# First stage of a convolution, attention and Fourier kernel: weights turned in several steps, squares three steps behind the seeds, nine chunks of q held back

## The edit

The queue of SyncE loads pieces of x up to 2 ahead of all weights but q's and k's, which are turned first; the other eleven come behind piece 3 and are turned in three groups at steps 6, 9 and 18. The prepared products move to step 26 and their use behind VectorE's loop. ScalarE's lags go from 9, 8, 7 (scale and shift, normalise, square) to 7, 6, 5, while the seed keeps its lag of 2. q is made in the steps for chunks 0 to 22; seven chunks are made at and behind the end of the steps, mixed with the last two chunks of k and context, and two in the second stage.

```diff
--- before.py
+++ after.py
@@ -243,8 +243,8 @@
         junk = 5
         center_tap = 7
         def seeds(n): return (32, 34)[n % 2]
-        first_held, early_held = 25, 4
-        def xf(t): return 18 + t % 2 if t < first_held else (32, 33, 29, 31, 15, 18, 19)[t - first_held]
+        first_held, tail_held, early_held = 23, 4, 7
+        def xf(t): return 18 + t % 2 if t < first_held + 2 else (29, 31, 15, 32, 33, 34, 35)[t - first_held - 2]
         def k_t(t): return 20 + t % 2
         def parts(n): return (22, 24, 0, 2)[n % 4]
         def part(t): return parts(t // 2) + t % 2
@@ -333,6 +333,9 @@
         def pair(slot):
             return ring[:, slot:slot + 2, :].rearrange("p s n -> p (s n)")
 
+        def quad(slot):
+            return ring[:, slot:slot + 4, :].rearrange("p s n -> p (s n)").rearrange("p (r n) -> p r n", n=W)
+
         def eight(slot):
             return pair(slot).rearrange("p (r n) -> p r n", n=W)
 
@@ -384,6 +387,7 @@
             return ap.rearrange("p (r n) -> p r n", r=4)
 
 
+        early_loads = sem("early_loads")
         loads = sem("loads")
         small_loads = sem("small_loads")
         dve_ready = sem("dve_ready")
@@ -468,6 +472,9 @@
         small_chain = sem("small_chain")
         weights_set = sem("weights_set")
         weights_chain = sem("weights_chain")
+        weights_turned = sem("weights_turned")
+        lows_set = sem("lows_set")
+        prepared_taken = sem("prepared_taken")
         gram_chain = sem("gram_chain")
         ksum_done = sem("ksum_done")
 
@@ -542,10 +549,12 @@
 
         block = ctx.enter_context(nc.Block())
         pieces_ahead = 8
-        n_setup, n_small = 1 + len(WEIGHTS), len(VECTORS) - 1 + 4
+        early_weights, group = 2, 4
+        n_setup, n_small = 1 + len(WEIGHTS) - early_weights, len(VECTORS) - 1 + 4
 
         nat = plane_b[:, H - len(WEIGHTS):H, :]
-        turned_weights = bank[:, 3:7, :].rearrange("p a (k n) -> p (a k) n", n=128)
+        turned_early = bank[:, 3, :].rearrange("p (k n) -> p k n", n=128)
+        turned_group = bank[:, 7, :].rearrange("p (k n) -> p k n", n=128)
 
         @block.sync
         def _(sp):
@@ -561,14 +570,17 @@
             load_rows(slice(0, ROWS + 1), x_first)
             load_rows(slice(ROWS + 1, PIECE + 1), x_in[0])
             sp.dma_start(squares[:, 0:2, :], squares_d[:, 0:2, :]).then_inc(squares_in, 16)
+            for i in range(early_weights):
+                sp.dma_start(nat[:, i, :], w[WEIGHTS[i]]).then_inc(early_loads, 16)
             load_piece(1)
-            sp.wait_ge(x_in[1], 16)
-            for i, name in enumerate(WEIGHTS):
-                sp.dma_start(nat[:, i, :], w[name]).then_inc(loads, 16)
+            load_piece(2)
+            moved(sp, placed, 0)
+            load_piece(3)
+            for i in range(early_weights, len(WEIGHTS)):
+                sp.dma_start(nat[:, i, :], w[WEIGHTS[i]]).then_inc(loads, 16)
             sp.dma_start(squares[:, 2:, :], squares_d[:, 2:, :]).then_inc(loads, 16)
-            for n in range(2, pieces_ahead):
-                if n > 2:
-                    moved(sp, placed, n - 3)
+            for n in range(4, pieces_ahead):
+                moved(sp, placed, n - 3)
                 load_piece(n)
 
             def load_q(t):
@@ -651,22 +663,33 @@
 
             pe.wait_ge(squares_in, 16)
 
+            def turn_some(first, last, to):
+
+                for i in range(first, last):
+                    ins = nc.tensor.transpose(to[:, i - first, :], nat[:, i, :], square("ident"))
+                ins.then_inc(weights_turned, 1)
+
             def turn_weights(t):
 
-                if t != 1:
+                if t == 1:
+                    pe.wait_ge(early_loads, 16 * early_weights)
+                    turn_some(0, early_weights, turned_early)
+                if t == 6:
+                    pe.wait_ge(loads, 16 * n_setup)
+                    turn_some(early_weights, early_weights + group, turned_group)
+                if t == 9:
+                    pe.wait_ge(weights_set, 2)
+                    turn_some(early_weights + group, early_weights + 2 * group, turned_group)
+                if t == 18:
+                    pe.wait_ge(lows_set, 1)
+                    turn_some(early_weights + 2 * group, len(WEIGHTS), turned_group)
+
+            def prepare(t):
+
+                if t != 26:
                     return
-                pe.wait_ge(loads, 16 * n_setup)
                 pe.wait_ge(small_loads, 16 * n_small)
-                for i in range(len(WEIGHTS)):
-                    last = nc.tensor.transpose(bank[:, 3 + i // 4, (i % 4) * 128:(i % 4 + 1) * 128],
-                                               nat[:, i, :], square("ident"))
-                last.then_inc(pe_ready, 1)
-
-            def prepare(t):
-
-                if t != 5:
-                    return
-                pe.wait_ge(dve_ready, 2)
+                pe.wait_ge(lows_set, 2)
                 mm(bank[:, 7, 256:257], head_of[:, :], scale8[:, :], start=True, stop=True)
                 mm(bank[:, 7, 0:128], ctx_x[:, :], weight("v0"), start=True, stop=True)
 
@@ -693,6 +716,8 @@
                 done(pe, normed_t, t)
                 if t < STEPS - 1:
                     done(pe, scaled, t, 1)
+                else:
+                    pe.wait_ge(prepared_taken, 1)
                 for k in range(4):
                     last = nc.tensor.transpose(bank[:, turned_bank(t), k * 128:(k + 1) * 128],
                                                xhat[:, t % 4, k, 0:128], square("ident"))
@@ -701,7 +726,7 @@
             def make_k(t):
 
                 if t == 0:
-                    pe.wait_ge(dve_ready, 2)
+                    pe.wait_ge(weights_set, 1)
                 done(pe, scaled, t)
                 done(pe, k_done, t, 2)
                 for k in range(4):
@@ -722,16 +747,25 @@
                               start=t == 0 and k == 0, stop=t == STEPS - 1 and k == 3)
                 last.then_inc(ctx_added, 1)
 
-            skewed([(2, last_two_at_once(turn_normed)), (0, center), (0, turn_weights), (0, prepare), (3, add_context), (2, last_two_at_once(make_k)),
-                    (2, before(first_held, make_q))])
+            skewed([(2, before(STEPS - 2, turn_normed)), (0, center), (0, turn_weights), (0, prepare), (3, before(STEPS - 2, add_context)),
+                    (2, before(STEPS - 2, make_k)), (2, before(first_held, make_q))])
+            turn_normed(STEPS - 2)
             make_q(first_held)
+            make_k(STEPS - 2)
+            turn_normed(STEPS - 1)
+            make_q(first_held + 1)
+            make_k(STEPS - 1)
+            add_context(STEPS - 2)
+            make_q(first_held + 2)
+            add_context(STEPS - 1)
+            make_q(first_held + 3)
             pe.wait_ge(small_dve, 1)
             nc.tensor.transpose(bank[:, 6, 0:128], ctx_x[:, :], square("ident")).then_inc(small_pe, 1)
-            make_q(first_held + 1)
+            make_q(first_held + 4)
             pe.wait_ge(small_dve, 2)
             mm(bank[:, 6, 0:128], ctx_t[:, :], weight("v0"), start=True, stop=True).then_inc(small_pe, 1)
-            make_q(first_held + 2)
-            make_q(first_held + 3)
+            make_q(first_held + 5)
+            make_q(first_held + 6)
             pe.wait_ge(small_dve, 3)
 
             def make_late_q(t):
@@ -983,13 +1017,13 @@
             def scale_shift(t):
 
                 done(act, normed, t)
-                if t < first_held:
+                if t < first_held + 2:
                     done(act, k_made, t, 2)
                     done(act, q_made, t, 2)
-                else:
-                    done(act, k_made, first_held - 1)
-                    done(act, q_made, first_held - 1)
-                    pair_done(act, conv0, STEPS - 4)
+                if t >= STEPS - 4:
+                    pair_done(act, conv0, STEPS - 4 if t < STEPS - 2 else STEPS - 2)
+                if t == 0:
+                    act.wait_ge(small_loads, 16 * n_small)
                 op(flat(xf(t)), bank[:, turned_bank(t), :], ACT.Identity, bias=vector("ln_b"), scale=vector("ln_g")).then_inc(scaled, 1)
 
             def finish_k(t):
@@ -1006,16 +1040,28 @@
 
             def keep_weights(t):
 
-                if t:
-                    return
-                act.wait_ge(pe_ready, 1)
-                op(weights[:, :, :], turned_weights[:, 0:len(WHOLE) + 1, :], ACT.Copy).then_inc(weights_set, 1)
-                op(weights_high[:, 1:, :], turned_weights[:, len(WHOLE) + 1:len(WEIGHTS), :], ACT.Copy
-                   ).then_inc(weights_set, 1)
-
-            skewed([(9, scale_shift), (8, normalize), (7, square_up), (7, keep_weights), (2, make_seed),
-                    (9, finish_k), (9, before(first_held, finish_q))])
-            for t in range(first_held, first_held + early_held):
+                if t == 0:
+                    act.wait_ge(weights_turned, 1)
```

(53 more changed lines are left out.)

## What the kernel has to compute

```python
e = conv3x3_depthwise(x + position) + conv_b
xf = (e - mean) * rsqrt(var + 1e-5) * ln_g + ln_b      # over channels, per pixel
q, k, v = relu(xf @ Wq), relu(xf @ Wk), xf @ Wv        # 8 heads of 16 channels
context = einsum("hnd,hne->hde", k, v); k_sum = k.sum(over n)
x = (q @ context) / max(q . k_sum, 1e-6) @ proj_w + proj_b + x
# layer 2: channel attention, depthwise conv, FFT filter with GELU weights, two gates
```

## Where the time went without the edit

| what, on the slowest core | before |
|---|---|
| first centring on TensorE starts | 15.69 |
| TensorE busy in 20 to 42 (22 us), granted clock | 6.09, 0.75 |
| TensorE busy in 42 to 74 (32 us), granted clock | 27.20, 0.82 |
| TensorE busy in 74 to 154 (80 us), granted clock | 80.00, 0.99 |
| VectorE, ScalarE busy in 74 to 154 | 71.46, 75.24 |
| TensorE busy in 154 to 195 (41 us), granted clock | 38.21, 1.00 |
| centring of the last chunk starts | 194.44 |
| TensorE busy in 195 to 219 (24 us), granted clock | 17.75, 0.79 |
| first read-out (second stage) starts | 218.57 |
| TensorE, VectorE, ScalarE, GpSimd busy over the span | 90%, 76%, 69%, 33% |

### Profiler output for the unedited kernel

One profiled execution on the slowest core, in us unless ns is written; L12 is line 12 of the kernel. 1 busy time (PEld: TensorE's weight loads), 2 busy tenths in 40 slices (PEclk: granted clock), 3 DMA queues, 4 the chain that ended last, 5 costly groups with the idle time before them and its releaser, 6 DMA issues.

```text
span 736.0 us, 15257 instructions; the slowest of 8 cores (728.6 to 736.0 us)
## 1 busy us (share of the span) xinstructions
PE 660.5 (90%) x4093; PEld 546.5 (74%) x4093; DVE 559.9 (76%) x826; ACT 510.4 (69%) x1198; POOL 244.4 (33%) x308
## 2 busy tenths in 40 slices
PE   1377999999878999999998999999997999999995
PEld 1266898888757999999987888888884665656653
DVE  5486899987317677777763368999998899999976
ACT  1185899998726777777764789888884765675553
POOL 3011000000002354445450346677774133332332
PEclk9868999999979999999998999999999999999998
DMA  5888576314017676666631112111220187878888
GB/s 132 181 201 198 134 163 156 98 55 129 1 51 220 202 206 197 205 199 201 187 130 57 58 58 59 46 57 58 59 72 1 16 105 97 111 94 122 116 104 129
DMA packets 44434, 85.82 MB, mean 117 GB/s; under 512 B 5432, under 2 KB 7488, under 8 KB 44352
## 3 DMA queue, kind: packets, MB, share of 16 engines
q1 hardware_dynamic: 33120, 61.23, 26.9%
q0 software_dynamic: 10800, 23.02, 22.7%
q10 hardware_dynamic: 432, 0.59, 0.3%
HBM read 43.93 MB, written 40.89 MB: 115 GB/s over the span
## 4 chain that ended last, share of the span: by engine, by line
PE 59%; DVE 16%; issue 11%; ACT 8%; DMA 3%; SPq 1%; DVEq 1%; POOL 0%; ACTq 0%; POOLq 0%
PE bank L843 6%; DVE ring L1477 6%; PE bank L747 4%; PE bank L826 4%; PE bank L811 4%; PE bank L833 3%; PE bank L708 3%; PE bank L721 3%; DVE ring L1246 3%; PE bank L686 3%; PE bank L865 3%; PE bank L715 3%; PE bank L647 3%; PE bank L688 3%; PE bank L649 3%
## 5 line engine op out<-in xcount | busy, mean ns | idle before, releaser
L1477 DVE SCALAR_TENSOR_TENSOR ring<-plane_a,taps,ring 128x1016 f32<-128x1016 f32 (+1 forms) x112 | 146.5, 1314 | 5.2
L1246 DVE SCALAR_TENSOR_TENSOR ring<-plane_a,taps,ring 128x1016 f32<-128x1016 f32 (+1 forms) x105 | 131.6, 1276 | 6.7 <-DVE ring L1246 0.9
L1575 POOL TENSOR_TENSOR ring_r<-ring,ring_r 128x512 fp32r<-128x512 f32 x31 | 39.5, 1275 | 177.6 <-ACT ring_r L1037 101.1
L647 PE MATMUL bank<-ring_r,weights_high 128*128 128x512 f32 x160 | 83.0, 519 | 3.2 <-ACT ring L1043 1.5
L686 PE MATMUL bank<-ring,plane_a 128*128 128x128 f32 x256 | 53.9, 295 | 21.3 <-DVE ring L1264 17.7
L1456 DVE TENSOR_TENSOR ring<-ring,bank 128x260 f32<-128x260 f32 x128 | 46.0, 417 | 35.4 <-ACT ring L1095 35.2
L843 PE MATMUL bank<-ring,squares 128*128 128x260 f32 x256 | 63.3, 391 | 0.4 <-DVE ring L1456 0.4
L649 PE MATMUL bank<-ring_r,weights_high 128*128 128x512 f32 x160 | 62.9, 393 | 0.0
L648 PE MATMUL bank<-ring_r,weights_low 128*128 128x512 f32 x160 | 62.4, 390 | 0.0
L1142 ACT ACTIVATE ring<-bank,vectors 128x512 f32<-128x512 f32 x32 | 22.1, 689 | 57.7 <-DVE ring L1523 57.6
L1623 POOL DMA_DIRECT2D out<-ring x28 | 24.1, 861 | 107.3 <-DVE ring L1534 88.2
(11 more groups left out here) (164 smaller groups left out, 1774.7 us busy)
## 6 DMA issues: line engine op xcount, KB each, us to landing
out<-ring POOLq DMA_DIRECT2D x58, 256.0 KB, 5.3
out<-ring SPq DMA_DIRECT2D x33, 256.0 KB, 2.7
q_scratch<-ring SPq DMA_DIRECT2D x32, 256.0 KB, 2.3
ring<-q_scratch SPq DMA_DIRECT2D x32, 256.0 KB, 3.7
ring<-in_x SPq DMA_DIRECT2D x32, 256.0 KB, 3.8
v_scratch<-ring SPq DMA_DIRECT2D x32, 256.0 KB, 2.6
plane_a<-v_scratch SPq DMA_DIRECT2D x32, 256.0 KB, 2.6
plane_a<-in_x SPq DMA_DIRECT2D x14, 512.0 KB, 5.0
```

What stands on the lines that cost most here:

```text
L647: mm(out, left[0], right[1], start=True, stop=False)
L1246: v.scalar_tensor_tensor(out=whole_of(parts(n), own[m]), in0=tap_rows(n, own[m]), scalar=taps0[:, own[m]:own[m] + 1], in1=whole_of(parts(n ...
L1477: v.scalar_tensor_tensor(out=held, in0=tap_rows(n, own[m]), scalar=taps1[:, own[m]:own[m] + 1], in1=held, op0=ALU.mult, op1=ALU.add).then_ ...
L1575: g.tensor_tensor(rounded(x1_low(t)), flat(x1_out(t)), rounded(x1_high(t)).bitcast(F32), ALU.subtract).then_inc(x1_low_done, 1)
```

## Forecast, written ahead of the run

TensorE's first stage was to be bound by a new seed-and-tap loop, 12.6 us a pair instead of 9.74, its last pair 20 us later; less 3 for the tail and 1 for a late query, 733 + 16 = 749 us, range 736 to 757.

## Measured

Change in run time: +6.0%.

The changed kernel takes 779.38 us in the median of all its runs (774.66 to 834.19) against 733.37 us. In the comparison the ratio is 1.060, with a 95% interval of 1.056 to 1.064: some 44 us slower. (That comparison leaves out the runs in which one die ran at a lower clock; the 834 us is one of them.) The prediction had said 749 us, within 736 to 757.

The account below looks back on a forecast made before the run.

Parts of the forecast that it names:

- The pace before: First stage: TensorE sets the pace after a slow head, 4.87 us a chunk, 9.74 a pair.
- The new loop: First stage, odd centring's end through squares, seed, two taps, signals: 5.7 us, against 2.92 us of TensorE work.
- A pair of 12.6 us: First stage: TensorE idles 2.8 us in each pair, so a pair takes about 12.6 us instead of 9.74.
- The stages: First stage: pairs convolved at 35.5 (second), 50 (third), 62.5 (fourth), 201 us (fifteenth); the last near 210.
- The rest of the gains: Outside the loop: cheaper head and setup, tail 3 us shorter, 1 us for one late query fewer.
- Head (6 us): First stage's start: VectorE's 8.95 us wait for the first deviation is cut; some 3 us return waiting on piece 2's seed.
- prepared weights (6): First stage: VectorE no longer stands 6.18 us for the products of prepared weights.
- tail (3): Between last centring and first read-out, 24 us: queries fill TensorE's waits, saving an estimated 3 us.
- one late query fewer (1): One late query fewer takes 1 us off the forecast time.
- The baseline: Last pair's centring started at 190.36 us before; the forecast near 210 is 20 us later, set against 733 us.
- The strongest way to the other side: TensorE's queue has slack for the late seed: 9.74 us a pair, end near 718; faster by over 2%: 0.09.

## Review

### Why the prediction was right in its direction and wrong in its size

**The main cause.** ScalarE's squares were moved from five to three steps behind its seeds, so the seed of the next pair waits for the squares of a chunk that can only be centred after the current pair's convolution; VectorE's last tap stands behind the tap that needs that seed, and TensorE's next centring behind the last tap. With the short lags the changed kernel takes 1.060 times the time before; with the long lags put back and all else of the change kept it takes 716.7 us, 0.976 times. The lags cost some 62 us, and the rest gains some 17. The 62 fall in two: with TensorE's waits filled by idle matmuls, so that its clock stayed up, the changed kernel took 756.7 us, so some 40 us are the loop's waiting and some 22 the slower clock behind the waits. The short lags alone, put into the kernel before, took 792.7 us.

**The pace before: right.** The forecast said that TensorE sets the pace of the first stage. It had, 9.74 us a pair, busy for 80.00 of 80 us (from 74 to 154). The one exception, 18.1 us, was the pair in which VectorE waited for the prepared weights, and the prediction counted that wait.

**The new loop: right, and where it said.** It had been said that from the end of an odd centring, squares, seed, two taps and signals take 5.7 us, and that TensorE has 2.9 us of work in that time. The trace after has 5.81 us, with 2.74 us of waiting; squares and seed took 2.8 of them, from 116.13 to 118.94, two taps 2.47, and the signals behind the seed and the taps 0.5 instead of 0.4. That the last tap's place closes the loop was shown apart: with that tap ahead of the next pair's first, and the late seed kept, the kernel took 734.4 us, 0.998 of before.

**A pair of 12.6 us: the step that failed.** It is the loop's length at full clock (9.74 and 2.8 make 12.5; 12.7 was measured where the clock held), and the sum took it for all pairs. The 13 pairs from the centring of chunk 3 to that of chunk 29 took 186.2 us, 14.3 each, 21 us more than 13 times 12.7. The reason is what the wait does to TensorE's clock. The timeline of one pair after, by windows (busy us with instructions of TensorE, weight loads, VectorE, ScalarE, GpSimd, then granted clock):

```profile
107.80:111.10 3.30, 3.30 (x17) 3.30 (x18) 3.09 (x3) 0.98 (x4) 0.00 (x0) 0.54 0.84 145
111.10:114.20 3.10, 3.10 (x25) 2.57 (x24) 2.69 (x4) 2.18 (x11) 0.00 (x0) 1.00 0.02 4
114.20:119.20 5.00, 5.00 (x40) 4.24 (x38) 0.37 (x2) 4.91 (x17) 0.00 (x0) 1.00 0.52 157
119.20:121.90 2.70, 0.01 (x1) 0.00 (x0) 2.70 (x4) 1.45 (x4) 0.88 (x1) 1.00 0.46 109
121.90:126.90 5.00, 4.96 (x39) 4.46 (x40) 4.79 (x5) 3.23 (x15) 0.00 (x0) 1.00 0.59 103
```

From 107.80 to 111.10, right behind a wait of 2.97 us, the granted clock is 0.54, near its lower level of 1.2 GHz, and the even chunk's centring takes 3.5 us (107.76 to 111.26) instead of 2.0 (121.94 to 123.97); it lies on the loop, so the pair, from one even centring to the next, grows by about as much, to 14.2 us. The next wait, of 2.74 us, was not followed by a fall, and that pair took 12.9. When twelve idle matmuls filled each of these waits, the granted clock stayed at 1.00, no pair took over 13.2 us, and the kernel took 756.7 us: some 22 us less, with more work in it, and at the upper edge of the forecast's 736 to 757. The Trainium skill, "TensorE: Matmul & The Clock Gate", section "HAM oscillation — how this bites in real kernels", describes this pattern for a loop that waits for transfers: the waits between bursts of matmuls throttle the engine again, so that the next burst starts cold. Here the wait is for a tap of VectorE, and the trace agrees for most pairs: 10 of 13 on core 3 took 14.0 us or more. The forecast chain said itself that TensorE would stand 2.8 us in each pair, and went on with durations of an engine that never stands.

**The stages, forecast against trace.** Second pair convolved at 35.5: 35.8. Third at 50: 49.1. Fourth at 62.5: 63.4. The fifteenth at 201: 220.5; these twelve pairs from the third on took 171.4 us, 19 more than twelve times 12.7, and that is the gap. The centring of the last pair at 210: 231.8. Up to the fourth pair the forecast was within a microsecond, the fourth by luck: the third came 0.9 us early, and the pair behind it took 14.3 us instead of 12.5.

**The rest of the gains: right in sum, and partly by luck.** Head (6 us), prepared weights (6), tail (3) and one late query fewer (1) were given about 16 us; with the long lags put back, the kernel gained 2.4% of 733, 17 us. The parts there were 4.0 us up to the centring of chunk 3, 8 in the pair with the prepared weights, some 2.6 in the other pairs and 1.0 between the last centring and the first read-out. In the changed kernel the tail gave 1.0 us on core 3 (21.9 became 20.9), not 3, and the second stage on that core took 2.4 us more rather than 1 less; what lengthened it stays open.

**The baseline: a small slip.** The sum compared with the slowest core of one profile, core 5, whose last pair was centred 2.6 us later and whose tail was 2.2 us longer than core 3's (first read-out at 218.6 against 213.8). That hid about 5 us of the difference. Added up: 16 us forecast, 21 from the clock, about 5 from the core compared with, and 3 from the second stage make 45, which is what core 3 shows.

**The strongest way to the other side**, TensorE's queue having slack for the late seed, was not met: TensorE waited 2.7 to 3.6 us for the last tap in every pair from the third to the fifteenth. The 718 us given for it leave out a term: the last pair 13 us earlier, 3 for the tail and 1 for the late query make 716.

### What to carry to other kernels

When one engine's functions are shifted against each other, write down for each pair of neighbours in its program order what the first waits for; a function that was free of a chain is drawn into it by standing behind one that is in it. Then follow the chain once round, through the other engines' program orders too: here a lag of five steps hid a loop that a lag of three exposed, and moving one tap opened it again. If the chain leaves TensorE standing in each turn, count what part of its work would cost at the lower clock: here waits of 2.7 to 3.6 us were followed by it in 10 of 13 pairs, and filling them kept the clock up. The Trainium skill, "Perfetto Trace Analysis", section "Optimization Strategy", advises to find the gaps on the engine that should be saturated and the semaphore behind each, and says that a gap that keeps repeating can mean too few buffers. Here the first part led to the cause; the buffers were not it, since with the same buffers and one tap moved TensorE's waits fell from 17.0 to 5.4 us in 80.

### What the runs showed of the hardware

Added matmuls made a kernel faster: 156 of them, 2.84 us for each twelve, took some 22 us off the whole. Waits of the same length had different ends: on core 3 of the changed kernel a wait of 2.73 us (before 149.10) was followed by 3.3 us at a granted clock of 0.50, and one of 2.74 us (before 121.94) by none, so the length of the wait alone doesn't decide it. The low clock lasted unequally long too: to 111.1 in the pair of 14.2 us, with 0.54, and in the pair of 16.2 us from 149.1 to 155.8, with 0.50 and then 0.59. With the short lags alone, put into the kernel before, a pair took 15.2 us in the mean instead of 14.3; 4.3 of the 11 us that the 13 pairs took longer are in one pair, 20.4 us against 16.1, in which VectorE waited 7.30 us for the products of the prepared weights. Why the others had a lower clock (0.84 against 0.90 from 74 to 154 us) stays open; no run here tells it apart.
